# A seventh pass of the down projection in seven products, and a plain rest of 8 chunks upon partial sums copied into PSUM

**Trace summary.** One profiled execution on the slowest core, in us unless ns is written; L12 is line 12 of the kernel. 1 busy time (PEld: TensorE's weight loads), 2 busy tenths in 40 slices (PEclk: granted clock), 3 DMA queues, 4 the chain that ended last, 5 costly groups with the idle time before them and its releaser, 6 DMA issues.

```text
span 1680.0 us, 24319 instructions; the slowest of 8 cores (1674.9 to 1680.0 us)
## 1 busy us (share of the span) xinstructions
PE 1632.7 (97%) x7769; PEld 752.0 (45%) x7848; DVE 1051.9 (63%) x1508; ACT 582.6 (35%) x946; POOL 123.8 (7%) x238
## 2 busy tenths in 40 slices
PE   3999999999999999999999999999999999999997
PEld 1544444444444444444444444444444444444443
DVE  4876554546764676577568557756856775655357
ACT  1643777755542222221222123122222212222014
POOL 0000100000010101010101000010101010101000
PEclk7999999999999999999999999999999999999999
DMA  9752752123485436553552645264364436454964
GB/s 230 232 95 52 118 95 38 26 51 112 140 186 116 82 70 101 101 92 60 101 101 52 115 85 101 51 115 86 67 110 86 90 55 122 80 96 77 230 162 158
DMA packets 42602, 173.75 MB, mean 103 GB/s; under 512 B 4848, under 2 KB 4976, under 8 KB 37488
## 3 DMA queue, kind: packets, MB, share of 16 engines
q0 software_dynamic: 33408, 121.65, 41.7%
q1 hardware_dynamic: 9072, 50.53, 8.9%
HBM read 277.02 MB, written 16.78 MB: 175 GB/s over the span
## 4 chain that ended last, share of the span: by engine, by line
PE 88%; DVE 6%; DMA 2%; issue 2%; ACT 2%; DVEq 0%; ACTq 0%; POOL 0%; SPq 0%; POOLq 0%
PE ps L777 43%; PE ps L783 17%; PE ps L711 5%; PE ps L700 5%; PE ps L553 4%; PE ps L903 4%; PE ps L747 2%; PE ps L675 2%; PE ps L646 2%; DMA xt<-x_tiles 2%; DVE bn L954 1%; PE ps L538 1%; DVE h1t L963 1%; DVE out_tm L1440 1%; DMA wvb<-wv_pe 1%
## 5 line engine op out<-in xcount | busy, mean ns | idle before, releaser
L777 PE MATMUL ps<-h,wpair 128*128 128x512 f16 x976 | 220.6, 379 | 0.0
L777 PE MATMUL ps<-h,wrow 128*128 128x512 f16 x976 | 220.6, 379 | 0.0
L777 PE MATMUL ps<-f,wpair 128*128 128x512 f16 x976 | 220.6, 379 | 0.0
L1209 DVE TENSOR_TENSOR wrow<-wpair 128x2048 bf16<-128x2048 bf16 x61 | 74.7, 1225 | 142.6 <-PE ps L777 142.6
L1647 ACT COPY ps<-ps 128x512 f32<-128x512 f32 x109 | 62.1, 570 | 248.4 <-PE ps L783 191.5
L777 PEld LDWEIGHTS ps<-h,wrow 128*128 128x128 bf16 x976 | 95.5, 98 | 115.1
L777 PEld LDWEIGHTS ps<-f,wpair 128*128 128x128 bf16 x976 | 95.5, 98 | 115.1
L777 PEld LDWEIGHTS ps<-h,wpair 128*128 128x128 bf16 x976 | 95.5, 98 | 115.2
L507 POOL DMA_DIRECT2D wpair<-wgu_pe x128 | 68.4, 543 | 838.7 <-PE ps L777 356.3
L711 PE MATMUL ps<-wob,qyh 128*128 128x512 bf16 x500 | 118.2, 379 | 1.6 <-DVE qyh L1145 1.0
L700 PE MATMUL ps<-h1own,wqp 128*128 128x512 f16 x384 | 113.8, 379 | 2.7 <-ACT zi L1581 2.1
(11 more groups left out here) (185 smaller groups left out, 2130.4 us busy)
## 6 DMA issues: line engine op xcount, KB each, us to landing
wpair<-wgu_pe POOLq DMA_DIRECT2D x128, 512.0 KB, 7.6
wpair<-wd_pe POOLq DMA_DIRECT2D x64, 512.0 KB, 7.4
xt<-x_tiles SPq DMA_DIRECT2D x15, 1024.0 KB, 7.1
wqp<-wq_pe POOLq DMA_DIRECT2D x16, 512.0 KB, 6.2
wob<-wo_t POOLq DMA_DIRECT2D x16, 512.0 KB, 12.6
xo<-x_tiles SPq DMA_DIRECT2D x8, 1024.0 KB, 6.7
x2s<-row SPq DMA_DIRECT2D x8, 1024.0 KB, 8.9
x2r<-x2s SPq DMA_DIRECT2D x8, 1024.0 KB, 27.5
```

The lines of the kernel that those rows point to most:

```text
L777: mm = t.matmul(bk, weights[:, c * 128:(c + 1) * 128], moving(c), start=(first and c == 0), stop=(c == 7), skip_group_check=True)
L1209: v.tensor_tensor(wrow.ap(), p.ap()[:, 1024:3072], _ap(p, 0, [[4096, 128], [3072, 2], [1, 1024]]), ALU.add).then_inc(v_p52, 1)
```

**Old kernel.**

| | us |
|---|---|
| time, median of 3 (lowest to highest) | 1680.82 (1680.42 to 1681.34) |
| the profiled execution, its time | 1681.56 |
| its span, slowest core (all cores) | 1680.0 (1674.9 to 1680.0) |
| TensorE busy | 1632.7 (97%) |
| VectorE busy | 1051.9 (63%) |
| ScalarE busy | 582.6 (35%) |
| TensorE's share of the chain that ended last | 88% |

**Task.**

```python
def _L0_ffn_ref(h_shard, w_gate_up, w_down):
    gate_up = jnp.einsum('bsh,oh->bso', h_shard, w_gate_up)
    gate, up = jnp.split(gate_up, 2, axis=-1)
    h = jax.nn.silu(gate) * up                      # 8192 hidden columns
    out = jnp.einsum('bsi,hi->bsh', h, w_down)
    return out
...
x = x + _layernorm(_L0_attn_ref(_layernorm(x), ...))
x = x + _layernorm(_L0_ffn_ref(_layernorm(x), ...))
```

**Change tried.** The passes become seven, so chunks 48 to 55 move from the plain rest into a pass. The rest is 8 chunks in 256 matmuls, tile by tile: ScalarE first copies each quarter of the partial sums from `out_tm` into a PSUM bank, the matmuls accumulate upon it (`start=False`), VectorE takes the statistics from PSUM, and ScalarE normalises from PSUM into `out_tm`. The four banks of a tile alternate with those of the next, so a bank is filled for tile t + 2 after tile t has been normalised out of it. The rest's eight blocks of weights lie in six ring places and in `u4` and `u3`. The residual is added in two halves, one after the second quarter's statistics of the next tile and one after its aggregate. `settle` runs twice in each of four entries, not once in each of eight; a table load of ScalarE is called for ahead of the tail.

```diff
 NFU = len(FU)
-NPASS = 6
+NPASS = 7
...
-    q, i = (j // 8, j % 8) if j < 48 else (6, j - 48)
-    return i if q == 6 else q % 2 if i == 0 else i + 1
+    q, i = divmod(j, 8)
+    return q % 2 if i == 0 else i + 1
 
 
 def freed(j):
 
-    q = min(j // 8, 6) - (2 if j % 8 == 0 and j <= 48 else 1)
+    q = j // 8 - (2 if j % 8 == 0 else 1)
     return XOF["d", q, 1, 3] + 1 if q >= 0 else 0
 
 
...
-           + [A("x2r7", [128, 2048], F32, R4)])
+           + [A("x2r7", [128, 2048], F32, R0 + 18432)])
...
-    def final_unit(r):
-
-        return 2 * NB + r
+    def final_part(r):
+
+        if r >= 6:
+            return (u4, u3)[r - 6].ap(), (d_f[r - 6], 16)
+        return ring(2 * NB + r), loaded(2 * NB + r)
 
...
-        for r in range(16):
-            n = final_unit(r)
-            if r < 8:
-                g.wait_ge(*block_used(NB - 4 + r // 2))
-            elif (r - 8) % 4 < 3:
-                g.wait_ge(p_w, (r - 8) // 4 * 3 + (r - 8) % 4 + 1)
-            else:
-                g.wait_ge(p_o, (r - 8) // 4 * 8 + 8)
-            g.dma_start(out=ring(n), in_=wd[48 + r, :, :]).then_inc(d_w[n % NRING], 16)
+        g.wait_ge(p_m3, XOF["d", NPASS - 1, 1, 3] + 1)
+        for r in (6, 7):
+            g.dma_start(out=final_part(r)[0], in_=wd[50 + 4 * (r // 2) + r % 2, :, :]).then_inc(d_f[r - 6], 16)
+        for r in range(6):
+            g.wait_ge(*block_used(NB - 4 + r // 2))
+            g.dma_start(out=final_part(r)[0], in_=wd[50 + 4 * (r // 2) + r % 2, :, :]).then_inc(d_w[(2 * NB + r) % NRING], 16)
...
-        def down(hb, k, tt, bk):
-            n = final_unit(hb * 4 + k)
-            for i in range(4):
-                ic = 4 * k + i
-                at = slot(48 + ic) * 1024 + tt * 128
-                mm = t.matmul(bk, a_sb.ap()[:, at:at + 128], ring(n)[:, i * 512:(i + 1) * 512],
-                              start=(ic == 0), stop=(ic == 15), skip_group_check=True)
+        def down(tt, hb, first, end):
+            for ic in range(first, end):
+                rows, ready = final_part(2 * hb + ic // 4)
+                if tt == 0 and ic % 4 == 0:
+                    t.wait_ge(*ready)
+                at = slot(56 + ic) * 1024 + tt * 128
+                mm = t.matmul(DB[4 * (tt % 2) + hb], a_sb.ap()[:, at:at + 128],
+                              rows[:, (ic % 4) * 512:(ic % 4 + 1) * 512],
+                              start=False, stop=(ic == 7), skip_group_check=True)
             return mm
 
-        for hb in range(2):
-            for k in range(4):
-                t.wait_ge(*loaded(final_unit(hb * 4 + k)))
-                if hb == 0:
-                    t.wait_ge(v_a, 126 if k == 0 else 128 if k == 3 else 96 + 8 * k + 8)
-                for tt in range(8):
-                    if k == 0 and hb == 0 and tt == 4:
-                        t.wait_ge(a_g1, g_of(NX - 1) + 1)
-                    elif k == 0 and hb == 0 and tt == 5:
-                        t.wait_ge(a_s2, g_of(NX - 1) + 1)
-                    elif k == 0 and hb == 0 and tt == 6:
-                        t.wait_ge(v_e, g_of(NX - 1) + 1)
-                    elif k == 0 and hb == 0 and tt == 7:
-                        t.wait_ge(v_a, 127)
-                    elif k == 0 and hb:
-                        t.wait_ge(v_of, tt + 1)
-                    mm = down(hb, k, tt, DB[tt])
-                    if k == 3:
-                        mm.then_inc(p_o, 1)
-                if k < 3:
-                    mm.then_inc(p_w, 1)
-        for tt in range(8):
-            for hb in (2, 3):
-                m = 2 * tt + hb - 2
-                t.wait_ge(v_of, 8 + m + 1)
-                for k in range(4):
-                    if tt == 0:
-                        t.wait_ge(*loaded(final_unit(hb * 4 + k)))
-                    mm = down(hb, k, tt, DB[m % 8])
-                mm.then_inc(p_o, 1)
-
+        t.wait_ge(v_a, 126)
+        for hb in range(4):
+            t.wait_ge(a_pre, hb + 1)
+            down(0, hb, 0, 7)
+        t.wait_ge(v_a, 128)
+        for hb in range(4):
+            down(0, hb, 7, 8).then_inc(p_o, 1)
+        for tt in range(1, 8):
+            for hb in range(4):
+                t.wait_ge(a_pre, 4 * tt + hb + 1)
+                down(tt, hb, 0, 8).then_inc(p_o, 1)
...
-                if j < 48 and j % 8 >= 4:
+                if j < 56 and j % 8 >= 4:
...
-            if is_g(x) and 50 <= e[1] < 58:
-                settle(e[1] - 50)
+            if is_g(x) and 57 <= e[1] < 61:
+                settle(2 * (e[1] - 57))
+                settle(2 * (e[1] - 57) + 1)
         finish_g(NX - 1)
 
-        def gather(m, hb, tt, bk):
-            o = out_tm.ap()[:, tt * 2048 + hb * 512:tt * 2048 + (hb + 1) * 512]
-            v.wait_ge(p_o, m + 1)
-            v.wait_ge(v_cv, 16)
-            v.tensor_tensor(o, o, bk, ALU.add).then_inc(v_of, 1)
-            v.wait_ge(v_of, m + 1)
-            v.bn_stats(bn6r.ap()[:, 24 * tt + 6 * hb:24 * tt + 6 * hb + 6], o).then_inc(v_st, 1)
-
-        for hb in range(2):
-            for tt in range(8):
-                gather(hb * 8 + tt, hb, tt, DB[tt])
         for tt in range(8):
-            m, k = 16 + 2 * tt, 32 + tt
-            gather(m, 2, tt, DB[2 * tt % 8])
-            if tt >= 1:
-                add_x2(v, tt - 1)
-            gather(m + 1, 3, tt, DB[(2 * tt + 1) % 8])
-            v.wait_ge(v_st, 16 + 2 * tt + 2)
+            k = 32 + tt
+            for hb in range(4):
+                m = 4 * tt + hb
+                v.wait_ge(p_o, m + 1)
+                if m == 0:
+                    v.wait_ge(v_a, 128)
+                v.bn_stats(bn6r.ap()[:, 6 * m:6 * m + 6], DB[4 * (tt % 2) + hb]).then_inc(v_st, 1)
+                if tt and hb == 1:
+                    add_x2(v, tt - 1, 0)
+            v.wait_ge(v_st, 4 * tt + 4)
             v.bn_aggr(ST[k % 2][1].ap(), bn6r.ap()[:, 24 * tt:24 * tt + 24]).then_inc(v_bn2, 1)
+            if tt:
+                add_x2(v, tt - 1, 1)
             v.wait_ge(a_rs, k + 1)
             v.tensor_scalar(ST[k % 2][3].ap(), ST[k % 2][1].ap()[:, 0:1], ST[k % 2][2].ap(), -1.0,
                             ALU.mult, ALU.mult).then_inc(v_nm, 1)
-        add_x2(v, 7)
-
-    def add_x2(v, tt):
+        for j in range(4):
+            add_x2(v, 7, j)
+
+    def add_x2(v, tt, j):
         n, b = parts_of(tt)
         w = 2048 // n
-        v.wait_ge(d_x2r[tt], 16)
-        x2 = x2r[tt]
-        for j in range(n):
-            part = out_tm.ap()[:, tt * 2048 + w * j:tt * 2048 + w * (j + 1)]
-            v.wait_ge(a_otn, b + j + 1)
-            v.tensor_tensor(part, part, x2.ap()[:, w * j:w * (j + 1)], ALU.add).then_inc(v_fin, 1)
+        if j == 0:
+            v.wait_ge(d_x2r[tt], 16)
+        part = out_tm.ap()[:, tt * 2048 + w * j:tt * 2048 + w * (j + 1)]
+        v.wait_ge(a_otn, 4 * tt + (4 // n) * (j + 1))
+        v.tensor_tensor(part, part, x2r[tt].ap()[:, w * j:w * (j + 1)], ALU.add).then_inc(v_fin, 1)
...
+        def quarter(tt, hb):
+            return out_tm.ap()[:, tt * 2048 + hb * 512:tt * 2048 + (hb + 1) * 512]
+
+        def preload(tt, hb):
+            if tt < 2:
+                x = NX - 2 + tt
+                if hb == 0:
+                    a.wait_ge(v_cv, 16)
+                    a.wait_ge(a_g1, g_of(x) + 1)
+                elif hb == 1:
+                    a.wait_ge(a_s2, g_of(x) + 1)
+                elif hb == 2:
+                    a.wait_ge(v_e, g_of(x) + 1)
+                else:
+                    a.wait_ge(v_a, 126 + 2 * tt)
+            a.copy(DB[4 * (tt % 2) + hb], quarter(tt, hb)).then_inc(a_pre, 1)
+
...
+            if x == NX - 1:
+                preload(0, 2)
+                preload(0, 3)
...
+        preload(0, 0)
+        preload(0, 1)
         finish_g(NX - 1)
+        a.activation(ST[0][2].ap(), eps_sb.ap(), AF.Ln).then_inc(a_tab, 1)
+        a.wait_ge(a_tab, 2)
+        for hb in range(4):
+            preload(1, hb)
 
         for tt in range(8):
             k = 32 + tt
             rstd(a, k)
             a.wait_ge(v_nm, 8 + tt + 1)
-            n, _ = parts_of(tt)
-            w = 2048 // n
-            for j in range(n):
-                part = out_tm.ap()[:, tt * 2048 + w * j:tt * 2048 + w * (j + 1)]
-                a.activation(part, part, AF.Identity, bias=ST[k % 2][3].ap(),
+            for hb in range(4):
+                a.activation(quarter(tt, hb), DB[4 * (tt % 2) + hb], AF.Identity, bias=ST[k % 2][3].ap(),
                              scale=ST[k % 2][2].ap()).then_inc(a_otn, 1)
+            if tt < 6:
+                a.wait_ge(a_otn, 4 * tt + 4)
+                for hb in range(4):
+                    preload(tt + 2, hb)
         a.wait_ge(d_out, 288)
```

More of the change, by code:

```diff
@@ L364, in build_nc @@
     d_out = S("d_out")
+    d_f = [S("d_f0"), S("d_f1")]
+    a_pre = S("a_pre")
     v_mix = S("v_mix")
@@ L368, in build_nc @@
     v_m, v_sum, v_y = S("v_m"), S("v_sum"), S("v_y")
-    v_x2, v_h2t, v_a, v_of, v_st, v_fin = S("v_x2"), S("v_h2t"), S("v_a"), S("v_of"), S("v_st"), S("v_fin")
```

(12 more changed lines are left out.)

**Estimate beforehand.** TensorE was taken to bound the kernel where the change acts: 1680.8 - 6.9 (32 matmuls) - 0.5 (the end) = 1673.4 us. Forecast 1673.6 us, range 1671.0 to 1679.5; chance of faster by over 0.2% 0.82.

**Effect.** The edit hardly moved the run time (-0.43%).

| | before | after |
|---|---|---|
| time, median, us | 1680.82 | 1673.63 (1672.96 to 1674.19) |
| ratio, 95% interval | | 0.9957 (0.9942 to 0.9972) |
| span of the profiled execution, slowest core | 1680.0 | 1672.6 |
| TensorE's share of the chain that ended last | 88% | 94% |

The change makes the kernel 7.2 us faster by the medians, 0.43%.

What follows compares the result with a forecast made beforehand.

Steps and rivals of the forecast that it cites:

- The mechanism: In passes and plain rest: TensorE is full in both, so one matmul less anywhere there saves 0.216 us.
- The main cause: Chunks 48 to 55: 256 matmuls of the rest become 224 in a seventh pass; 32 go, 6.9 us less.
- The price of a matmul: In the rest before the change: 512 matmuls in 110.5 us, so 0.216 us each.
- VectorE's extra work in the pass: Seventh pass: about 3.5 us of seeds and sums and some units in each entry of 6.0 us should stay hidden.
- The end after the last matmul: After TensorE's last matmul: 7.0 us before; the 0.68 us gathering addition goes; a gain of 0.5 us was kept.
- The half row that VectorE adds between aggregate and scale: At the kernel's end: half of the row before, 1.22 us, added there, hides ScalarE's square root.
- The rhythm of the new rest: Per tile: ScalarE 6.4 us, VectorE 6.2, TensorE 6.9; fits narrowly; if stretched to 8.0 us, 8.7 us more in all.
- The rows of x2: Needed from about 10 us after the passes, not 65; eight landed after median 27.5 us, so one per tile just kept.

**Why the prediction was right.**

The forecast was 1673.6 us, the measured median 1673.63 (ratio 0.9957, 0.9942 to 0.9972). The mechanism was right. The agreement to 0.03 us is luck: the forecast's own sum was 1673.4, the 0.2 us on top stand for no term, the interval of the ratio is 2.5 us wide to either side, and the kernel before itself measured 1680.8 us once and 1681.5 later.

**The main cause.** 256 plain matmuls became a pass of 224, and TensorE is the limit both where they left and where they went. The profile before showed it: 109.9 us busy and 0.6 us idle for the 512 matmuls of the rest, and no wait of TensorE for another engine in the passes. In the profile after the rest began 48.2 us later and was 54.8 us shorter, which leaves 6.7 us; 32 x 0.216 us is 6.9. The weight loads, one for each matmul, went from 7848 to 7816. (Another 0.7 us was gained behind the last matmul, see below.) The test of it: with one product of each entry of the seventh pass multiplied twice, 32 matmuls more and the new rest untouched, the kernel took 1680.9 us, against 1681.5 for the kernel before measured beside it, and its rest began 7.1 us later than in the kernel after. The gain was gone.

**The price of a matmul** was taken as 0.216 us from the rest before. The kernel whose rest has nine matmuls per quarter in place of eight ran 288 of them in 62.17 us, 0.216 each, in 1680.4 us overall. The Trainium skill, page "TensorE: Matmul & The Clock Gate", section "Step-by-step: what each phase is for", gives about 216 ns from one matmul of 512 columns to the next; this trace agrees.

**VectorE's extra work in the pass stays hidden**: so it did. The seventh pass gives VectorE about 43 us of work more, and TensorE's idle time before the products of the seven passes is 0.0 us.

**The end after the last matmul** was forecast to gain 0.5 us, from the gathering addition (0.68 us) that goes. From the last matmul to the last addition's end it took 1669.86 - 1663.48 = 6.4 us against 7.0, and 0.7 us less up to the end of the span. The term is right to 0.2 us, but made up of other parts. Timeline of the kernel before, whose last matmul ended at 1670.17:

```profile
1670.56 0.68 DVE L1412 TENSOR_TENSOR out_tm<-out_tm,ps 128x512 f32<-128x512 f32 x1
```

and of the kernel after, last matmul at 1663.48, statistics from 1663.58:

```profile
1664.83 1.23 DVE L1414 TENSOR_TENSOR out_tm<-out_tm,x2r 128x1024 f32<-128x1024 f32 x1 [0.19 <-issue]
1665.12 0.20 ACT L1422 ACTIVATE rs<-rs 128x1 f32<-128x1 f32 x1
1665.97 0.21 DVE L1402 TENSOR_SCALAR nm<-bn,rs 128x1 f32<-128x1 f32 x1
```

The addition with its hand-over was worth 0.78 us. Another 0.29 us came from VectorE's start: before, it was still adding a residual when the last bank was ready and began 0.39 us after TensorE, now 0.10. About 0.5 us was given back. The half row that VectorE adds between aggregate and scale was to hide ScalarE's root; it is longer than the root, so tile 7's shift began at 1665.97 us although the root had been ready at 1665.32.

**The rhythm of the new rest** was forecast as 6.4 us per tile for ScalarE and 6.2 for VectorE against TensorE's 6.9, with banks refilled 1 us ahead. With half the matmuls taken out of tiles 1 to 7 the kernel took 1667.2 us, and its timeline shows outright the loop of ScalarE (four quarters normalised, four banks filled, the root, the hand-overs): 5.97 us per tile. The two engines fit, with 0.9 us of room, and the banks were refilled 0.8 us ahead. The loop was put 0.4 us too long: four normalisations take 2.79 us and four copies 2.14, 4.93 us in place of 8 x 0.6 = 4.8, but root and hand-overs together only 1.0 in place of 1.6.

**The rows of x2** were forecast to arrive just at the pace at which they are used, since eight had landed after a median of 27.5 us. This step missed, harmlessly: the median fell to 16.5 us and the last landed after 24.9, and it was so on all eight cores (medians 14.1 to 16.5 us, before 25.4 to 28.0). The likely reason is the weights. From 1555 to 1612 us of the kernel before, the queue that brings them took 51.4% of the DMA engines' time and the queue with x2 45.3%; from 1603 to 1660 us of the kernel after it was 6.8% and 72.0%. No run put the eight loads back, so the cause is argued and not shown.

**What the copies into PSUM are worth.** The forecast priced the loop with them, but did not say what the seventh pass would do without them. With VectorE adding each bank to the partial sums, as before the change, and the same seven passes and 256 matmuls, the kernel took 1687.1 us, 13.5 more, and 0.35% slower than before the change: VectorE then needs 8.24 us per tile. So the seventh pass gives no gain without the copies, and the new rest gives none unless the pass saves its 32 matmuls: the pass takes 32 matmuls off TensorE, and the copies move 32 additions from VectorE, which a rest half as long would have made the limit, to ScalarE, which had room.

**What to carry to other kernels.**

Work may be taken from a saturated engine only as far as the next one lets it: when a stage's matmuls are halved, add up, tile by tile, what every other engine does there, hand-overs included, and compare it with the new, shorter time of TensorE. If one engine is over, look for a form that gives its work to another; here, adding a partial sum through the accumulator cost VectorE nothing and ScalarE a copy of 0.58 us. A latency read from the old profile may hold only under the old load: ask what ran beside it and whether the change removes it.

**What the runs showed of the hardware.**

ScalarE's instructions of 128x512 fp32 took different times, where I had put all at about 0.6 us each. In the kernel after, four copies from SBUF into PSUM took 2.14 us and four normalisations from PSUM into SBUF 2.79; the same four from SBUF into SBUF took 2.93 in the kernel without the copies. Two groups of copies, both from PSUM, tell the operation and the place apart:

```profile
L1621 ACT COPY ps<-ps 128x512 f32<-128x512 f32 x117 | 66.7, 570 | 286.2 <-PE ps L779 223.4
...
L1645 ACT COPY s1b<-ps 128x512 f32<-128x512 f32 x61 | 35.7, 586 | 157.3 <-PE ps L773 157.1
```

A copy takes 570 ns into PSUM and 586 into SBUF. The Trainium skill, page "ScalarE: Activation LUTs", section "Step-by-step: what each stage is for", says that ScalarE reaches PSUM faster than SBUF as a destination; this trace agrees, by 16 ns of 586. The operation counts for more: from PSUM into SBUF a normalisation, with its scale and shift, takes 778 ns and a copy 586.

In the rest the granted clock fell only where TensorE had waited. In the kernel with half the matmuls it was 0.72 in two stretches of 6 us, which are partly at 1.2 and partly at 2.4 GHz, and 1.00 in those between. The stretches (start:end, length, busy us of each engine, granted clock, DMA share, GB/s):

```profile
1620.00:1626.00 6.00, 4.59 (x14) 1.82 (x15) 5.06 (x9) 5.41 (x11) 0.00 (x0) 0.72 1.01 314
...
1644.00:1650.00 6.00, 4.75 (x15) 1.87 (x16) 5.11 (x9) 5.41 (x11) 0.00 (x0) 0.72 1.03 365
```

and TensorE's timeline:

```profile
1621.41 4.44 PE L900 MATMUL ps<-wpair,a_sb 128*128 128x512 bf16 x12 [3.65 <-ACT ps L1638]
...
1633.33 2.75 PE L900 MATMUL ps<-wpair,a_sb 128*128 128x512 bf16 x12 [2.35 <-ACT ps L1638]
```

After 3.65 us of waiting twelve matmuls took 4.44 us in place of 2.75. The length of the last wait alone does not decide it: after waits of 2.35 us the twelve took 2.75 us at 1633.33 and at 1639.29, and 4.44 at 1645.25. It cost nothing there, because ScalarE was the pace: the normalisations of its tiles still began 5.96 us apart. In the kernel after, whose one wait was 0.2 us, the clock stayed at 1.00 through the rest.
